# The same operations in other orders on four engines of a vision block with a mixture of experts

## The edit

No operation is added or taken away; only the order in the engines' lists differs.

- VectorE: the second half's taps, `short(1)`, stand behind `first_gate_a(1)` and not ahead of `first_gate_b(1)`. In the first part `normalise(3)` stands ahead of `cut(0, 2)`.
- ScalarE: the high parts of weight pieces are made earlier, three of them between `silu_a(1)` and `silu_b(1)`; in the loop three are left instead of five.
- GpSimd: the low parts of these pieces follow them, so that `exponentials(0)` stands behind all of `low_w1` and two of `low_w2`.
- TensorE: `project(0)` stands ahead of `filter_spectrum()`.
- In the loop the normalisation, the transposes and splits of tiles 2 to 4 and the second routing come one or two steps later.

```diff
-W2_STEPS = {1: 2, 5: 3, 7: 4, 9: 5}
-W1_STEP = 3
+W2_STEPS = {1: 3, 3: 4, 6: 5}
 LN2_STEPS = {3: 2, 4: 3, 5: 4}
-NORM_LAG = 3
-ROUTE_STEP = 13
+NORM_LAG = 4
+ROUTE_STEP = 15
-TR2_LAG = 5
+TR2_LAG = 7
@@ GpSimd
             low_w1(2)
+            low_w1(3)
+            low_w1(4)
             inverse_deviation(1, 0)
             inverse_deviation(1, 1)
             small_lows()
-            low_w1(3)
-            exponentials(0)
+            low_w1(5)
             low_w2(0)
             low_w2(1)
-            low_w1(4)
+            exponentials(0)
+            low_w2(2)
+            low_w2(3)
             inverse_deviation(1, 2)
             inverse_deviation(1, 3)
             inverse_deviation(1, 4)
-            low_w1(5)
-            low_w2(2)
-            low_w2(3)
             low_w2(4)
@@ ScalarE
             silu_a(1)
+            high_w1(3)
+            high_w1(4)
+            high_w2(0)
             silu_b(1)
             project(3)
...
             load_table(ACT.Gelu)
-            high_w1(3)
+            high_w1(5)
             normalise(0)
             normalise(1)
-            high_w2(0)
+            high_w2(1)
             cut_tile(1, 0, tr2_done, TR2_BANK[0])
             cut_tile(1, 1, tr2_done, TR2_BANK[1])
-            high_w1(4)
-            high_w2(1)
+            high_w2(2)
...
-                if i == W1_STEP:
-                    high_w1(PIECES - 1)
@@ VectorE
             embed(3)
+            normalise(3)
             cut(0, 2)
-            normalise(3)
             embed(4)
...
             spectrum(2)
-            short(1)
             first_gate_b(1)
             residual(0)
             stats(1, (0,), h2_s)
...
             spectrum(3, (1,))
             first_gate_a(1)
+            short(1)
             cut(1, 0)
             cut(1, 1)
@@ TensorE
             transpose(0, 2, 2, tr_done)
+            project(0)
             filter_spectrum()
-            project(0)
             transpose(0, 3, 3, tr_done)
```

## The computation

```python
h = tok(x)                                   # patches @ W.T + b
xn = layernorm(h)
x_short = depthwise_conv1d(xn, w_short, pad=1) + b_short          # three taps
x_proj, z_proj, v1, v2 = split(xn @ w_in + b_in, 4)
conv = depthwise_conv1d(x_proj, filt, pad=L // 2)[:, :, :L]       # long filter
h = h + (conv * v1 * v2 * silu(z_proj) + x_short) @ w_out + b_out
xn = layernorm(h)
probs = softmax(xn @ router_w + router_b); gates = top 2 of 8
h = h + sum over e of gates[:, e] * (gelu(xn @ w1[e] + b1[e]) @ w2[e] + b2[e])
```

## The kernel as it stood

| quantity | value |
|---|---|
| median of 3 executions | 116.99 us (116.29 to 117.21) |
| profiled execution | 116.23 us, span 114.2 us |
| TensorE (PE) busy | 104.3 us, 91% |
| VectorE (DVE) busy | 80.0 us, 70% |
| ScalarE (ACT) busy | 57.7 us, 51% |
| GpSimd (POOL) busy | 37.1 us, 32% |
| mean granted TensorE clock | 0.948 |

### One profiled run, no edit

How to read it: one execution, slowest core, us unless ns; L and a number is a source line. 1 busy time by engine, 2 the same in 40 slices (tenths; PEclk the granted TensorE clock), 3 DMA queues, 4 the chain that set the end, 5 groups by cost and what they waited for, 6 DMA issues and landing times. The chain is left out here.

```text
span 114.2 us, 2188 instructions
## 1 busy us (share of the span) xinstructions
PE 104.3 (91%) x748; PEld 95.4 (84%) x748; DVE 80.0 (70%) x252; ACT 57.7 (51%) x136; POOL 37.1 (32%) x47
## 2 busy tenths in 40 slices
PE   5999995999998399999897899999999999999980
PEld 2499974879887389998695789999999999999980
DVE  2017896589999742804698679986568777988890
ACT  2201648998047590071949982564552555544300
POOL 8000010487300680898049994680000000000000
PEclk9999999999999965559999999999999999999997
DMA  2999999910000000000000000000001000000002
GB/s 48 394 416 378 333 397 395 368 52 3 0 0 3 0 6 0 0 0 0 0 0 0 6 0 0 6 3 0 0 15 59 0 0 0 0 0 9 0 0 86
DMA packets 4272, 8.49 MB, mean 74 GB/s; under 512 B 529, under 2 KB 1958, under 8 KB 4262
## 3 DMA queue, kind: packets, MB, share of 16 engines
q1 hardware_dynamic: 3766, 7.55, 18.5%
q10 hardware_dynamic: 432, 0.79, 1.9%
q0 software_dynamic: 64, 0.02, 0.1%
HBM read 7.92 MB, written 0.44 MB: 73 GB/s over the span
## 5 line engine op out<-in xcount | busy, mean ns | idle before, releaser
L550 ACT ACTIVATE x_s<-bank,pk 128x256 f32<-128x256 f32 (+1 forms) x36 | 17.9, 497 | 27.9 <-PE bank L909 27.9
L786 DVE TENSOR_TENSOR gmhl<-x_s,gmhl 128x256 fp32r<-128x256 f32 (+1 forms) x54 | 20.6, 412 | 13.6 <-ACT gmhl L564 13.6
L909 PE MATMUL bank<-xth,w_h 128*128 128x256 f32 (+1 forms) x72 | 23.0, 323 | 0.5 <-ACT x_s L550 0.5
L909 PE MATMUL bank<-xtl,w_h 128*128 128x256 f32 (+1 forms) x72 | 21.1, 306 | 0.0
L1113 PE MATMUL bank<-w_hl,gmhl 128*128 128x192 f32 (+1 forms) x74 | 20.2, 273 | 0.0
L1112 PE MATMUL bank<-w_hl,gmhl 128*128 128x192 f32 (+1 forms) x74 | 20.2, 273 | 0.0
L1111 PE MATMUL bank<-w_hl,gmhl 128*128 128x192 f32 (+1 forms) x74 | 20.1, 271 | 0.0
L798 DVE SCALAR_TENSOR_TENSOR h_s<-bank,gt,h_s 128x192 f32<-128x192 f32 (+1 forms) x47 | 17.4, 408 | 0.5
L909 PEld LDWEIGHTS bank<-xth,w_h 128*128 128x128 f32 x72 | 14.4, 201 | 1.6 <-ACT x_s L550 1.2
L564 ACT ACTIVATE gmhl<-x_s 128x256 fp32r<-128x256 f32 (+1 forms) x36 | 15.6, 437 | 0.0
L909 PEld LDWEIGHTS bank<-xtl,w_h 128*128 128x128 f32 x72 | 14.4, 200 | 0.0
(11 more groups left out here) (134 smaller groups left out, 207.3 us busy)
## 6 DMA issues: line engine op xcount, KB each, us to landing
stage<-w SPq DMA_DIRECT2D x6, 384.0 KB, 10.2
stage<-w SPq DMA_DIRECT2D x6, 288.0 KB, 12.3
x_s<-xt SPq DMA_DIRECT2D x3, 384.0 KB, 6.7
win_s<-win SPq DMA_DIRECT2D x1, 768.0 KB, 8.9
tokw_s<-tokw ACTq DMA_DIRECT2D x2, 288.0 KB, 4.7
x_s<-xt SPq DMA_DIRECT2D x3, 192.0 KB, 4.7
out<-h_s SPq DMA_DIRECT2D x4, 96.0 KB, 1.7
pkl<-late SPq DMA_DIRECT2D x1, 192.0 KB, 9.9
```

The costliest lines, as they stand in the source:

```text
L550: nc.scalar.activation(ge[:, i % GE_RING, :w], bank[6 + i % 2][:, :w], ACT.Gelu, bias=par_s[:, P_B1 + j:P_B1 + j + 1]).then_inc(gelu_done, 1)
L786: last = v.tensor_tensor(gmhl[:, i % RING, dst], whole[:, src], gmhl[:, i % RING, src].bitcast(f32), ALU.subtract)
L909: last = mm(dst, a, b, start=start and k == 0, stop=stop and k == len(terms) - 1)
```

## Expected

TensorE was taken to bound the kernel, busy 104.3 of 114.2 us. Terms 1.7 + 5.1 + 1.0 - 2.0 = 5.8 us, about 6 us less at most, gave 111.0 us predicted, range 108.2 to 115.0.

## Timing with the edit

Run time went down by 3.5%.

| quantity | before | after |
|---|---|---|
| median | 117.1 us (4 executions, 116.29 to 117.41) | 113.05 us (4 executions, 112.56 to 114.31) |
| profiled execution, span | 116.23 us, 114.2 us | 113.19 us, 111.0 us |
| TensorE busy, mean granted clock | 104.3 us, 0.948 | 99.5 us, 0.994 |
| span without TensorE's busy time | 9.9 us | 11.5 us |
| VectorE busy | 80.0 us | 83.1 us |

The ratio is 0.965 with a 95% interval of 0.958 to 0.972: 3.5% faster. In the comparison with the experiments the kernel before took 116.07 us (7 executions, 111.4 to 117.23); the 111.4 us belong to the one execution in which its clock stayed at 1.0, while it was 0.934 to 0.955 in the other six.

A forecast was written before the change was run, and what follows sets the result against it.

The forecast's parts named there:

- The clock: TensorE's work from 40 to 52 us, behind its largest stall, would need 5.1 us less at full clock.
- The four tap operations of the second half as the cause of the stall: Four taps in the VectorE chain ending TensorE's wait, 1.8 us in all; without them the product comes up to 1.8 us earlier.
- The stall itself: TensorE's 2.1 us wait ahead of the second half's inverse transforms shrinks to some tenths, counted as 1.7 us gained.
- The longer lags in the loop: Two later TensorE waits, on the normalised tile (0.8 us) and the split (0.7 us), mostly go: about 1 us.
- The swap in the front: At the start, no gain: TensorE's next project operation waits for ScalarE's eviction, which stays where it is.
- The time given back: 2 us taken back for GpSimd's weight splits colliding with VectorE and for merges reached before their sums are ready.
- The collision that was forecast: GpSimd's splits at about 29 to 34 us over VectorE's additions and taps: four hits could cost about 2 us.
- One reason in that term: At full clock, merges behind the third up-projection come before the second half's sums are ready; within the 2 us for both.
- The forecast way to a slower time: GpSimd collision eats the 1.8 us, an equal stall stands elsewhere, the clock falls again: 117.5 us; slower had chance 0.06.

## Afterwards

### Why the prediction was right in its mechanism and too high in its gain

The main cause of the measured outcome is the granted clock. The kernel before had a stall of TensorE of 2.1 us ahead of the second half's inverse transforms, and behind it TensorE ran at half clock for some 10 us (granted clock 0.62, 0.50 and 0.60 in three stretches of 4 us). With the change it runs there at 1.00, and its busy time over the whole kernel falls from 104.3 to 99.5 us. Filling that stall with useless matmuls and moving nothing brought the clock back as well, and 4.5 us (116.07 to 111.59 us). The clock, the shorter stall and the shorter waits in the loop together are worth more than the 4.05 us by which the time fell (117.1 to 113.05 us), because GpSimd's new order gave some 3.5 us back.

How much of the gain is the clock shows in one more number: in the single execution in which the kernel before kept its clock it took 111.4 us, less than every execution of the changed kernel (112.56 to 114.31 us). As far as one execution can say, the set of moves loses time where the clock stays up anyway.

Point by point:

- The clock: 5.1 us were forecast from the three stretches behind the stall, and TensorE's busy time fell by 4.8 us. Right. The Trainium skill, page "TensorE: Matmul & The Clock Gate", Part 1, says that the clock has two levels, 1.2 and 2.4 GHz, that the lower one is the default, and that activity releases it. The traces agree: cut into pieces of 0.5 us, the kernel before shows 0.50 from 41.0 to 51.0 us and 1.00 ahead of 40.5 and behind 51.5 us, with a value between them only in the pieces where it changes.
- The four tap operations of the second half as the cause of the stall: right. Moved alone in the kernel before, they gave 110.46 us, with the stall at 0.5 us; put back in the changed kernel, they gave 117.38 us, with the stall at 2.3 us and the clock at 0.50 behind it.
- The stall itself was to shrink by 1.7 us and shrank by 1.3 us, from 2.1 to 0.8 us. Of what is left 0.3 us came with GpSimd's new order, since the taps moved alone left 0.5 us, and so did the changed kernel with GpSimd's list put back. In time the stall's own length is worth 1.1 us: that is how much less the kernel with the taps moved took than the one with the stall filled (110.46 against 111.59 us).
- The longer lags in the loop: 1.0 us was forecast. TensorE's waits in that part were 0.5, 0.8 and 0.7 us before and are 0.4 and 0.5 us after, so 1.1 us by the list of waits. No run had the lags alone; together with ScalarE's moves and the two moves in the front they are worth 1.0 us, the changed kernel with GpSimd's list put back (109.5 us) against the taps moved alone (110.46 us).
- The swap in the front, one projection ahead of the filter's spectrum: no gain was forecast. TensorE's wait of 1.3 us on the normalised tile became 0.3 us there and 0.9 us at the projection that waits for ScalarE's eviction. Right by the waits; this part was not run alone.
- The time given back is the term that was mis-sized. The forecast took 2 us for the collision of GpSimd's weight splits with VectorE and for waits ahead of the later merges (matmuls of the output projection) together. With GpSimd's list alone put back as it was, the changed kernel took 109.5 us instead of 113.05, so the term is 3.55 us by the times of two comparisons. Of this the waits show 3.2 us: 1.3 us ahead of the first merge, 1.6 us ahead of the later ones and 0.3 us ahead of the inverse transforms (0.8 against 0.5 us).
- The collision that was forecast, four hits at about 2 us of VectorE, came so: ahead of the first merge two taps took 1.24 and 1.23 us instead of 0.49, and two additions 0.80 and 0.77 us instead of 0.46 and 0.45, which is 2.1 us. The second collision, with the routing, was not forecast.
- One reason in that term was at most half right: the later merges were to wait because at full clock TensorE reaches them before the sums are ready. With GpSimd's list put back the clock is at full too, and no merge waits, if only just: the sums end at 44.88 us and the merges begin at 44.93 us. The 1.6 us came from the second collision: ahead of these sums in VectorE's list stands the routing, where a subtraction of 128x16 elements took 0.87 us instead of 0.17 and a conversion of 128x4 elements took 1.06 us instead of 0.17. The full clock has a part in it all the same: with the taps put back the clock was at half, the routing came behind the splits, both operations took 0.17 us, and no later merge waited.

How the collision looks: VectorE's tap operations, with both tensors in SBUF, take 0.49 us alone and 1.23 to 1.25 us while GpSimd subtracts tensors of 128x384 in 1.1 us; the product with one operand in PSUM takes 0.44 us in either case. The Trainium skill, page "SBUF — State Buffer", section "Who interferes with whom", says that a VectorE instruction with two inputs in SBUF contends with a GpSimd instruction that reads SBUF, and that the pair of ports which the two engines share is an exclusive lock. The traces agree for the subtractions: a tap operation ends 0.3 us behind the end of a split. They differ for GpSimd's raising to a power, which also reads SBUF and did not hold up VectorE's additions (0.44 us, shown at the end). The conversion, held up too, has only one tensor as its input.

The forecast way to a slower time, a stall of the same length elsewhere with the clock down again, did not come in the profiled execution: the new waits were 1.3 and 1.6 us, and the clock stayed at 1.00 in every stretch of TensorE's work behind them.

### What to carry to other kernels

A stall of TensorE has two prices, its own length and the clock behind it, and the second can be the larger by far (here 4.5 us against 1.1): look at the granted clock of the stretch behind each stall, and count what the work there would take at full clock. Before many operations are put into new orders, move alone the few in the chain that ends the longest stall: here four operations on one engine gave 110.5 us, and the full set of moves 113.05 us. Idle time of GpSimd is not free time when VectorE is in the chain at that moment with operands in SBUF; in the loop, where VectorE itself waits, such splits lengthened its operations and left TensorE's wait for them at 0.5 us.

### What the runs showed of the hardware

That one and the same kernel loses its clock or keeps it had not been expected. Of seven executions of the kernel before in one comparison six had a mean granted clock of 0.934 to 0.955 and took 115.53 to 117.23 us, and one kept 1.0 and took 111.4 us. In the changed kernel's profile waits of 1.3 and 1.6 us left the clock at 1.00; one of its four executions had a mean clock of 0.963 and took 114.31 us, and where it lost the clock is not recorded.

A VectorE operation can lose more time than one GpSimd instruction lasts. In the changed kernel one low part of an activation took 2.94 us instead of 0.42, as long as two splits of 1.4 us that ran behind each other. First VectorE, then GpSimd:

```profile
58.99 0.42 DVE L785 TENSOR_TENSOR gmhl<-x_s,gmhl 128x256 fp32r<-128x256 f32 x1
...
59.66 2.94 DVE L785 TENSOR_TENSOR gmhl<-x_s,gmhl 128x256 fp32r<-128x256 f32 x1
```

```profile
59.51 2.81 POOL L354 TENSOR_TENSOR w_hl<-stage,w_hl 128x576 fp32r<-128x576 f32 x2
```

Not every GpSimd operation holds VectorE up. While GpSimd raised 128x16 elements to a power for 2.92 us, from 46.99 to 49.91 us, VectorE's additions with both tensors in SBUF kept their 0.44 us:

```profile
48.21 0.44 DVE L702 TENSOR_TENSOR y_b<-y_b,xs_b 64x288 f32<-64x288 f32 x1
48.58 0.44 DVE L702 TENSOR_TENSOR y_a<-y_a,xs_a 128x288 f32<-128x288 f32 x1
```
